# A PSUM ring of four double slots, with the weighted sums of the first attentions as ring items

### What is the reference?

```python
# H = 16 heads of 8 in the two first attentions, D = 128, x: (8, 512, 128)
def attention0(x, W_qkv, b_qkv, W_out, b_out):
    slopes = 2.0 ** (8.0 * arange(0, -16, -1) / 16)
    q, k, v = heads(x @ W_qkv.T + b_qkv)
    scores = einsum('bhqd,bhkd->bhqk', q, k) / sqrt(8)
    probs = softmax(scores - slopes[:, None, None] * abs(pos[None] - pos[:, None]), axis=-1)
    out = einsum('bhqk,bhkd->bhqd', probs, v)
    return merge(out) @ W_out.T + b_out

def attention1(...):                     # the same without the distances
    ...

def last_layers(x, ...):                 # two layers, 8 heads of 64
    for l in range(2):
        q, k, v = heads(shift_token(x) @ wqkv[l])
        q, k = rotary_xpos(l2norm(q) * qs, l2norm(k) * ks)
        x = x + local_attention(q, k, v) @ wo[l]      # windows of 64, and the one before
        h = layernorm(shift_token(x)) * lg + lb
        a, g = split(h @ w1 + b1)
        x = x + (a * gelu(g)) @ w2 + b2
    return x

x = layernorm(x + attention0(x))
x = layernorm(x + fp4_ffn(x))            # fp4_linear(silu(gate) * up)
x = layernorm(x + attention1(x))
x = layernorm(x + last_layers(x))
```

### Which lines change?

The ring gets a fourth slot of 1,024 columns in place of the two banks. A weighted sum becomes a ring item: for a pair of heads, 4 tiles of keys times 2 halves of the queries times 2 heads, each matmul with 256 columns of queries and 32 stationary columns (of which 9 are used) where it had 512 and 9. The `s2` items of a group go pair by pair and not key tile by key tile, there are six units of probabilities and not four, each sum is copied to `oT` in two copies of 256 columns, and the division is done in two operations. The keys of the local layers stay in three parts of 128 and not four, their outputs in two, with a wait each; the two order strings are new, with the added items in them.

```diff
@@ -29,6 +29,8 @@
 SLOTS = 64
+RING = 4
+UNITS = 6
 INTER = 352
...
@@ -52,10 +54,10 @@
 
-BOTH_ORDER = ("0001000110000000000010010010102101000201000010002010002000000010200021020010000200020022000020002000"
-              "2200320030300300303033030010110000001100101001020010000220010010200001000102000010200020000000020100"
-              "00020200200000000020000000003000000200020020203030030003003303003303")
-LAST_ORDER = ("1111111121122111222211222222232233333333111111111121212122221122222222323333333333")
+BOTH_ORDER = ("0010100010000110100012010001000010201000002100000000000210002002010200000021000202000300200202000200"
+              "0000020020000300000030000330330030300000001100101000011100010201011000002000000210001020210001000200"
+              "000000020002000200002000020000000200302002000020020000000303300000003000033003003033")
+LAST_ORDER = ("1111111211121212122121222223222233333333111111111121212122221122222322223333333333")
...
@@ -131,7 +133,7 @@
         self.n = len(items)
-        self.per = [len(range(k, self.n, 3)) for k in range(3)]
+        self.per = [len(range(k, self.n, RING)) for k in range(RING)]
         self.before = before
...
@@ -139,18 +141,18 @@
     def slot(self, name):
-        return self.place[name] % 3
+        return self.place[name] % RING
 
 
-        return turn * self.n + self.before[3] + self.place[name] + 1
+        return turn * self.n + self.before[RING] + self.place[name] + 1
 
 
-        need = {} if claim is None else {self.slot(claim): self.place[claim] // 3}
+        need = {} if claim is None else {self.slot(claim): self.place[claim] // RING}
         for name in names:
-            need[self.slot(name)] = max(need.get(self.slot(name), 0), self.place[name] // 3 + 1)
+            need[self.slot(name)] = max(need.get(self.slot(name), 0), self.place[name] // RING + 1)
         return [(slot, turn * self.per[slot] + self.before[slot] + count) for slot, count in need.items()]
...
@@ -174,12 +176,16 @@
         rest = ahead[3:]
-        for n, u in enumerate(units):
+        for n, u in enumerate((t, pr) for pr in range(2) for t in range(T)):
             out += [("s2", (g,) + u)] + rest[:1]
             rest = rest[1:]
-            if n == 2 and g:
+            if n == 1 and g:
+                out += [("pv", (g - 1, 1))]
+            if n == 3 and g:
                 out += [("oT", (g - 1,))]
-    out += [("oT", (QUADS - 1,))]
+            if n == 5:
+                out += [("pv", (g, 0))]
+    out += [("pv", (QUADS - 1, 1)), ("oT", (QUADS - 1,))]
     return out
...
@@ -193,13 +199,12 @@
 
-        ring = [ctx.enter_context(nc.psum_tensor(f"ring{i}", [P, 1024], F32)) for i in range(3)]
-        pv_bank = [ctx.enter_context(nc.psum_tensor(f"pv_bank{i}", [P, 512], F32)) for i in range(2)]
+        ring = [ctx.enter_context(nc.psum_tensor(f"ring{i}", [P, 1024], F32)) for i in range(RING)]
         FRONT, BACK = front_steps(), [head_steps(), local_steps(), foot_steps()]
         WEIGHTS = weight_steps()
-        FIRST = Segment(interleaved([FRONT, WEIGHTS], "0" * 26 + "1000010000001" + "0" * 12 + "1001" + "0" * (len(FRONT) - 50)), [1, 0, 0, 1])
+        FIRST = Segment(interleaved([FRONT, WEIGHTS], "0" * 26 + "1000010000001" + "0" * 12 + "1001" + "0" * (len(FRONT) - 50)), [1] + [0] * (RING - 1) + [1])
         BOTH = Segment(interleaved([FRONT] + BACK, BOTH_ORDER), FIRST.after(1))
...
@@ -242,19 +246,20 @@
 
-        fbig = sb("fbig", [P, 9 * 1024])
+        fbig = sb("fbig", [P, 5 * 1024 + UNITS * 1024])
         raw_b = fbig[:, 0:3 * D]
         aug = sb("aug", [P, 2, T, H, SLOTS], BF16)
-        v_aug = sb("v_aug", [P, T, H, HD + 1])
+        v_all = sb("v_all", [P, T * H * (HD + 1) + 32])
+        v_aug = v_all[:, 0:T * H * (HD + 1)].rearrange("p (t h d) -> p t h d", t=T, h=H)
         qkT = fbig[:, 0:4096].bitcast(BF16).rearrange("p (g b c s) -> p g b c s", g=QUADS, b=2, c=2)
         max_r1 = sb("max_r1", [P, T, 4])
-        prob = fbig[:, 5120:9216].rearrange("p (n m s) -> p n m s", n=4, m=2)
-        oT = sb("oT", [P, 2, S])
+        prob = fbig[:, 5120:5120 + UNITS * 1024].rearrange("p (n m s) -> p n m s", n=UNITS, m=2)
+        oT = sb("oT", [P, 2, 2, 2 * P])
         rsum = sb("rsum", [P, T * 4])
...
@@ -275,11 +280,11 @@
         xTb = sb("xTb", [P, S])
-        bbig = sb("bbig", [P, 10 * 1024])
+        bbig = sb("bbig", [P, 9 * 1024])
         lqk = bbig[:, 0:2048].rearrange("p (b s h d) -> p b s h d", b=2, s=2, h=LH)
         lrs = bbig[:, 4096:6144].rearrange("p (b s h d) -> p b s h d", b=2, s=2, h=LH)
-        lqkT = bbig[:, 6144:10240].rearrange("p (c s) -> p c s", c=8)
+        lqkT = bbig[:, 6144:9216].rearrange("p (c s) -> p c s", c=8)
         lprob = sb("lprob", [P, 2, LH, P])
...
@@ -306,7 +312,7 @@
         filled = sem("filled")
-        freed = [sem(f"freed{i}") for i in range(3)]
+        freed = [sem(f"freed{i}") for i in range(RING)]
         prep_v = sem("prep_v")
...
@@ -626,25 +630,19 @@
                                     a, "mT", g)
                         elif kind == "s2":
                             yield (a, "s2") + i
-                            if k >= 4:
-
-                                act.wait_ge(pv_done, n * 32 + a * 16 + (k - 4) // 2 + 1)
-                            release(copy(prob[:, k % 4].rearrange("p m s -> p (m s)"), take(a, "s2", *i)[:], ACT.Exp,
+                            if k >= UNITS:
+                                past = (k - UNITS) // T
+                                act.wait_ge(filled, seg.filled((a, "pv", past // 2, past % 2), turn))
+                            release(copy(prob[:, k % UNITS].rearrange("p m s -> p (m s)"), take(a, "s2", *i)[:], ACT.Exp,
                                          scale=UNIT[i[2]] if a == 0 else 1.0),
                                     a, "s2", *i)
                             k += 1
-                            if i[1:] == (0, 1) and i[0]:
-                                pv_out(a, i[0] - 1)
-                        elif kind == "oT" and i[0] == QUADS - 1:
-                            yield (a, "oT") + i
-                            pv_out(a, QUADS - 1)
+                        elif kind == "pv":
+                            yield (a, "pv") + i
+                            g, pr = i
+                            release(copy(oT[:, g % 2, pr, :], take(a, "pv", g, pr)[:, 0:2 * P]), a, "pv", g, pr)
                     yield (a, "aT")
                     release(copy(attT[:], take(a, "aT")[:, 0:S]), a, "aT")
-
-                def pv_out(a, g):
-
-                    act.wait_ge(pv_done, n * 32 + a * 16 + 4 * g + 4)
-                    copy(oT[:, g % 2, :], pv_bank[g % 2][:]).then_inc(oT_ready, 1)
 
                 yield from attention(0)
                 yield ("f", "xqT")
...
@@ -701,7 +699,9 @@
                     else:
-                        release(copy(lqkT[:, :, t * P:(t + 1) * P], take(*L, "rT", t)[:].rearrange("p (c q) -> p c q", c=8)),
+                        if t == 3:
+                            act.wait_ge(filled, seg.filled((*L, "sc", 1), turn))
+                        release(copy(lqkT[:, :, t % 3 * P:t % 3 * P + P], take(*L, "rT", t)[:].rearrange("p (c q) -> p c q", c=8)),
                                 *L, "rT", t)
...
@@ -722,7 +722,9 @@
                     else:
-                        release(copy(loT[:, :, t * P:(t + 1) * P], take(*L, "lt", t)[:, 0:S].rearrange("p (c q) -> p c q", c=4)),
+                        if t >= 2:
+                            act.wait_ge(filled, seg.filled((*L, "wo", 0), turn))
+                        release(copy(loT[:, :, t % 2 * P:t % 2 * P + P], take(*L, "lt", t)[:, 0:S].rearrange("p (c q) -> p c q", c=4)),
                                 *L, "lt", t)
...
@@ -920,10 +921,13 @@
                             dve.drain()
-                            release(V.tensor_tensor(att[:, :, 32 * g:32 * g + 32].rearrange("p t (j d) -> p t j d", j=4),
-                                                    o4[:, :, 0:HD].rearrange("p (t j) d -> p t j d", t=T),
-                                                    rsum[:].rearrange("p (t j) -> p t j", t=T).unsqueeze(3).broadcast_to([P, T, 4, HD]),
-                                                    ALU.mult), a, "oT", g)
+                            for pr in range(2):
+                                j0, step = (2 * pr, 1) if a else (pr, 2)
+                                both = att[:, :, 32 * g:32 * g + 32].rearrange("p t (j d) -> p t j d", j=4)[:, :, j0:j0 + step + 1:step, :]
+                                last = V.tensor_tensor(both, o4[:, 8 * pr:8 * pr + 8, 0:HD].rearrange("p (t m) d -> p t m d", t=T),
+                                                       rsum[:, 8 * pr:8 * pr + 8].rearrange("p (t m) -> p t m", t=T).unsqueeze(3).broadcast_to([P, T, 2, HD]),
+                                                       ALU.mult)
+                            release(last, a, "oT", g)
```

(56 more changed lines are left out.)

### What does the profiler show before the change?

One profiled execution on the slowest core, in us unless ns is written; L12 is line 12 of the kernel. 1 busy time (PEld: TensorE's weight loads), 2 busy tenths in 40 slices (PEclk: granted clock), 3 DMA queues, 4 the chain that ended last, 5 costly groups with the idle time before them and its releaser, 6 DMA issues.

```text
span 2729.9 us, 46387 instructions
## 1 busy us (share of the span) xinstructions
PE 1945.9 (71%) x17137; PEld 1064.3 (39%) x17137; DVE 1618.5 (59%) x2700; ACT 1394.0 (51%) x1894; POOL 690.4 (25%) x836
## 2 busy tenths in 40 slices
PE   5647686786868777686867878687777868677656
PEld 2231344443433434433443344434344344333434
DVE  6345556657477665756566574766657565665333
ACT  3425563655646555464645555464645646465323
POOL 0000323204141232313242041412323132411431
PEclk7766798898988899898988979788997979888777
DMA  3000000000000000000000000000000000000000
GB/s 109 1 4 1 1 2 5 1 6 1 1 5 1 6 1 5 1 1 6 1 5 1 6 1 1 5 1 6 1 5 1 1 6 2 1 1 5 1 1 5
DMA packets 20865, 14.58 MB, mean 5 GB/s; under 512 B 6819, under 2 KB 19469, under 8 KB 20621
## 3 DMA queue, kind: packets, MB, share of 16 engines
q1 hardware_dynamic: 20621, 11.32, 1.4%
HBM read 9.21 MB, written 2.10 MB: 4 GB/s over the span
## 4 chain that ended last, share of the span: by engine, by line
PE 37%; issue 20%; DVE 18%; ACT 11%; DVEq 5%; POOL 3%; ACTq 3%; POOLq 2%; DMA 0%; SPq 0%
PE ring L1075 8%; PE pv_bank L1155 6%; ACT fbig L569 5%; DVE neg_max L914 4%; PE ring L1131 3%; PE ring L1142 3%; ACT lprob L569 3%; DVE lneg L999 2%; ACTq L699 2%; PE ring L1293 2%; PE ring L1247 2%; PE ring L1331 2%; PE ring L1367 2%; PE ring L1175 2%; PE ring L1319 2%
## 5 line engine op out<-in xcount | busy, mean ns | idle before, releaser
L569 ACT ACTIVATE fbig<-ring 128x1024 f32<-128x1024 f32 (+5 forms) x696 | 726.4, 1063 | 440.0 <-PE ring L1121 144.3
L914 DVE TENSOR_REDUCE neg_max<-ring 128x2 f32<-128x1024 f32 x512 | 608.7, 1219 | 288.1 <-PE ring L1121 148.8
L569 ACT ACTIVATE bbig<-ring 128x1024 f32<-128x1024 f32 x192 | 190.7, 1034 | 253.2 <-PE ring L1075 213.8
L525 POOL TENSOR_TENSOR lrn<-lss,neg_half 128x16 f32<-128x16 f32 x64 | 201.0, 3141 | 462.8 <-DVE lss L979 458.0
L1155 PE MATMUL pv_bank<-fbig,v_aug 128*9 128x512 f32 x2048 | 288.3, 637 | 37.4 <-ACT fbig L569 36.8
L1131 PE MATMUL ring<-fbig 51*128 51x512 bf16 (+1 forms) x1024 | 224.8, 447 | 121.4 <-ACT lprob L569 45.0
L1142 PE MATMUL ring<-fbig 51*128 51x512 bf16 (+1 forms) x1024 | 212.9, 417 | 68.3 <-ACT fbig L569 28.7
L1075 PE MATMUL ring<-ident,bbig 128*128 128x128 f32 x585 | 108.0, 341 | 185.7 <-DVE bbig L988 167.4
L529 POOL TENSOR_TENSOR bbig<-bbig,rot_s 128x256 f32<-128x256 f32 x256 | 195.9, 795 | 0.0
L569 ACT ACTIVATE lprob<-ring,lneg 128x128 f32<-128x128 f32 x512 | 139.0, 383 | 110.4 <-DVE lneg L999 108.5
L469 POOL TENSOR_TENSOR rstd<-mv,neg_half 128x4 f32<-128x4 f32 x48 | 55.2, 1149 | 549.7 <-DVE mv L795 549.7
(11 more groups left out here) (159 smaller groups left out, 3473.5 us busy)
## 6 DMA issues: line engine op xcount, KB each, us to landing
x_next<-in_x SPq DMA_DIRECT2D x8, 256.0 KB, 2.9
out<-res SPq DMA_DIRECT2D x8, 256.0 KB, 2.9
wl_qkv<-in_wl_qkv SPq DMA_DIRECT2D x1, 1536.0 KB
w<-in_w SPq DMA_DIRECT2D x1, 682.0 KB
rot_c<-in_rot_c SPq DMA_DIRECT2D x2, 256.0 KB
rot_s<-in_rot_s SPq DMA_DIRECT2D x2, 256.0 KB
wl_o<-in_wl_o SPq DMA_DIRECT2D x2, 256.0 KB
part<-in_alibi_b SPq DMA_DIRECT2D x1, 256.0 KB, 5.0
```

Source lines behind the costliest of these rows:

```text
L525: G.tensor_tensor(lrn[:, t, :], lss[:, t, :], neg_half[:, 0:16], ALU.pow).then_inc(lrn_ready, 1)
L569: return nc.scalar.activation(dst, src, func, **k)
L914: release(V.tensor_reduce(neg_max[:, g, t, 2 * pr:2 * pr + 2], take(a, "s1", *i)[:].rearrange("p (m s) -> p m s", m=2), op=ALU.max, axis=A ...
```

### How fast was the old version?

| | before |
|---|---|
| median of 3 runs | 2,725.95 us (2,724.26 to 2,726.5) |
| the profiled execution | 2,731.67 us, span 2,729.9 us |
| PE busy | 1,945.9 us (71%) |
| PE weight loads (PEld) | 1,064.3 us (39%) |
| VectorE (DVE) busy | 1,618.5 us (59%) |
| ScalarE (ACT) busy | 1,394.0 us (51%) |
| GpSimd (POOL) busy | 690.4 us (25%) |
| mean granted TensorE clock | 0.86 of full speed |

### What was expected?

The prediction took the hand-over through PSUM, with three slots between TensorE and ScalarE or VectorE, to bound the kernel. It summed 2,726 - 80 (fourth slot) + 15 (added work) = 2,661 us, 8 times in 10 between 2,590 and 2,735 us.

### What happened to the run time?

The kernel now needs 2.8% less time.

The changed kernel takes 2,650.91 us (median of 4 runs, 2,645.34 to 2,651.21), beside 2,726.22 us for the kernel before on the same chip: a ratio of 0.972, 95% interval 0.9703 to 0.9737, or 75 us less.

What follows compares the result with a forecast made beforehand.

Steps and rivals of the forecast that it cites:

- the hand-over through PSUM bounds the kernel: From about 290 to 2,500 us no engine is full; TensorE fills PSUM slots, ScalarE or VectorE empties them, three slots limiting.
- six groups with 197.7 us together: TensorE's waits before the two score steps and weighted sums, for ScalarE exponentials or VectorE maxima: six rows, 197.7 us.
- the slot is worth 80 us: A fourth PSUM ring slot was to take away part of TensorE's six rows of waits, an estimated 80 us.
- The four tenths of the waits: Share of the six rows' 197.7 us of TensorE waits that the fourth slot should remove, about four tenths.
- the added work costs 15 us: 64 extra ScalarE copies, 10 us, and 64 small VectorE operations, about 10 us; 15 us of the two on the path.
- the way to slower: Bursts of 16 matmuls, some 2 us, delay next scores 0.5 us each: 64 us; order gives nothing; 2,790 us; slower 0.18.
- the order of steps is worth nothing in the sum: The new order strings got no term in the forecast's sum, 2,726 - 80 + 15.
- six units and the narrower local buffers cost nothing: Six probability units change when work is done, not how much; narrower local key and output buffers cost next to nothing.

### Why the total was forecast well, and two of its terms were not

The main cause of the gain is the fourth slot of the PSUM ring, and the new order of steps is the second. With the sums by pairs and six units of probabilities, taking that slot away and putting the sums back in two banks costs 154 us in the new order of steps (2,805 us for 2,651) and 96 us in the old one (2,811 for 2,715). But it is not the whole of the change: from 2,726 us, one way to add it up is +85 for the new form of the weighted sums, -96 for the slot, -64 for the new order, which gives 2,651. Another way gives other terms: the new order alone in the kernel before costs 142 us (2,868), the form then gives 63 (2,805) and the slot 154. The terms are sizes along a path, and below the first path is meant. In it the form and the slot together give only 11 us.

**That the hand-over through PSUM bounds the kernel: right, but its waits do not measure it.** The forecast read it from TensorE's many waits of about a microsecond in front of the score steps and the sums, six groups with 197.7 us together. In the changed kernel their counterparts have 128.4 us, 69 less, while VectorE's and ScalarE's work stayed within 13 us of what it was. With the form and the order held fixed, the slot takes these waits from 223.7 to 137.5 us and the time from 2,811 to 2,715 us. With the new order fixed it takes them from 209.8 to 128.4 us, about as much, but the time from 2,805 to 2,651 us, far more. TensorE's idle time as a whole fell by only 26 us from the kernel before to the changed one; 55 us are in its busy time (1,945.9 to 1,890.7), which the forecast did not look at.

**That the slot is worth 80 us: near, and a little low.** It is 96 us in the order of before. The four tenths of the waits had no row behind them, so that the 80 us came near is in part luck. In the new order it is 154 us, so the slot has no price of its own. No run has four slots with shorter bursts: some of the 96 us may be what the slot gives back of the bursts' cost.

**That the added work costs 15 us: the term that failed.** The forecast counted instructions: 64 more copies at 160 ns, and some small VectorE operations. The counting was sound, as ScalarE's copies to `oT` went from 38.0 to 49.7 us of busy time and the divisions' products from 18.7 to 22.8 us. What it left out of the sum is how long TensorE is taken at a stretch. A step of the sums took it for 1.04 us before; a pair's sum takes it for 1.93 us, and in the 2,811 us kernel one took 3.26 us where the granted clock was low. Meanwhile no new scores come, ScalarE runs through its exponentials, and its next instruction is the copy of the sum, or an exponential into a unit that the sum must free. ScalarE's wait in front of these copies is 7.2 us before and 204.1 us with the sums by pairs, three slots and the old order, and that kernel takes 85 us more than the one before. Splitting each of its bursts in two, with the same matmuls (the first half then earlier, each pair in a bank of its own), gives 2,734 us: 77 of the 85 us come from how the bursts lie, by their length or by the late start of their first half. The wait is a sign and no price: with four slots in the old order it is still 201.9 us, at 96 us less, and with three slots in the new order it is 131.7 us, at 2,805 us. The trace shows ScalarE taking its steps in the program's order: in the changed kernel it waits 0.91 us, copies the sum at 1,002.12 us, and starts the next exponential at 1,002.53 us. By the Trainium skill's page "PSUM — Partial Sum Buffer", section "Engine vs sequencer instructions", the queues of ScalarE and VectorE are strict FIFO, and these rows agree.

**The forecast had named this as the way to slower.** It gave bursts of some 2 us and 64 us for them, with the order giving nothing and no term for the slot, and 2,790 us in all. The bursts were there (1.93 us in the timeline) and splitting them gave back 77 us where there are three slots, but they are a part of the change that comes with the slot, not instead of it: with the order of before, slot and bursts together came to 2,715 us. It was wrong to treat the two as alternatives.

**That the order of steps is worth nothing in the sum: wrong.** With four slots the new order is worth 64 us (2,715 to 2,651). It is not better by itself: in the kernel before it costs 142 us, and with three slots and the new form it gives 6. What it changes with four slots can be read in part. TensorE's wait for the rotated keys falls from 175.8 to 99.1 us, and ScalarE's wait in front of the copies of the sums from 201.9 to 118.7 us; TensorE's waits for the local layers' exponentials rise from 41.1 to 111.1 us and that for the quantised input from 69.3 to 122.5 us. Which of the moved steps pays was not tried.

**That six units and the narrower local buffers cost nothing: right for the buffers.** Alone in the kernel before they give 2,722 us, 0.9981 of it. The six units have no run of their own. They are needed for the sums' place: with four, and each sum right behind its last exponential, the kernel took 2,779 us, and each of the 128 copies waited, 286.9 us in all.

So the forecast of 2,661 us was 10 us off because misses cancelled, and that is luck: the cost of the new form of the sums was put 70 us too low, and the gain of the order was put 64 us and that of the slot 16 us too low.

What stays open: why the slot takes more from the time in the new order than from the waits, how much of the 77 us is the bursts' length and how much the earlier start of their first half, and how the slot's gain divides between the room of a fourth slot and the freeing of the ring from the banks. With the sums in a ring of three the kernel takes 2,841 us, and with the sums in banks beside it 2,805 us, so 128 more items in three slots cost 36 us, and the fourth slot under them gives 190; both figures are of the new order only.

### What carries over to other kernels?

Many short waits in front of a full ring are a sign that a buffer slot is missing between the engines, but they don't give its worth: a slot took 86 us from them and 96 us from the time in one order of steps, 81 us and 154 us in another. What is added has to be priced by how long it takes an engine at a stretch, and when, as well as by its busy time: the same matmuls in one late burst in place of two halves, the first of them earlier, cost 77 us with three slots, and the engine behind them stood idle in front of its copies for 204.1 us in place of 67.3. A static order of steps is part of the structure it was made for: carried over to the kernel before, the new order lost 142 us, more than the whole change gives (75), so a new structure is judged with its own order, and a forecast needs a term for it.

### What did the runs show of the hardware?

- Weighted sums with 32 stationary columns and 256 moving ones take TensorE about as long as those with 9 and 512: 32 instructions in 1.93 us, where 16 of the wider ones (two steps of 1.04 us) do the same work. The weight loads went from 2,048 of 89 ns in the mean to 4,096 of 114 ns, 31.5 to 126.1 us of busy time, while the matmuls' busy time fell from 288.3 to 264.3 us in the changed kernel; with the same matmuls in the order of before it was 292.8 us with four slots and 300.1 us with three.
- The same 32 matmul instructions took 1.93 us at a granted clock of 1.00 and 3.26 us in a stretch whose mean granted clock was 0.53.
- A ScalarE copy of 256 columns takes 383 ns, where 592 ns for 512 and 1,024 ns for 1,024 columns had given an estimate of 376 ns.
